# Every F(4,3) plane of a residual convolution kernel in plain float32, image 1's first convolutions as planes too, and one order of steps for each engine

## The chip, the cores and the metric

The kernel runs on the 8 cores of one Trainium2 chip. Each core works on two images of its own and nothing is exchanged. The metric is the device time in microseconds of the slowest core.

## The reference

The input is 16 images of 64 channels by 64 by 64 in float32. `w1`, `w2` are 3x3 convolutions of 64 channels to 64.

```python
for _ in range(3):
    t = relu(conv(x, w1) + b1)
    x = x + (1/3) * (conv(t, w2) + b2)
x = relu(x)
# attention over the pixels, 8 heads of 8 channels
qkv = einsum('oc,bchw->bhwo', qkv_w, x)       # k and v: layer norm per head
kv  = einsum('bhnd,bhne->bhde', k, v) / N
ret = einsum('bhnd,bhde->bhne', q, kv) + x
u   = gelu(o1_w @ ret)
out = gelu(o2_w @ u + x)
```

## The kernel before, in words

**Layout.** A core holds its two images with 128 partitions: 64 channels of the even columns above 64 channels of the odd columns, so that a row of 64 pixels is 32 slots and a 3x3 tap row is two matmuls of 128x128 weights. Padded tiles have a pitch of 33. There are three steps of two convolutions each, step by step for image 0 and image 1 in turn, then the attention part of both.

**First convolution of a step (`CONV0`).** Five chunks of 13 (the last 12) rows, each 3 tap rows x 2 slots. Operands are held as two float32r parts, `x_high` + `x_low` and `w_high` + `w_low`, and each product is made in three passes (high x high, low x high, high x low; `PASSES`), 18 matmuls of 430 (396) columns a chunk. ScalarE makes the high part (L500, L542), VectorE the low part by a subtraction (L798). ScalarE drains the bank through relu into `ts` (L507), GpSimd clears a border column (L464, L465).

**Second convolution (`SPREAD`, `LOW`, `PRODUCT`, `MERGE`, `UPDATE`).** It uses the F(4,3) scheme along the rows: for each half image VectorE turns `ts` into six planes (L685 to L700; "a spread", seven instructions in three pairs of planes), ScalarE copies each pair to a high part (L522), VectorE subtracts the low part (`planes_low`, L816), TensorE multiplies each plane by transformed weights in three passes (12 matmuls of 256 columns a pair), ScalarE drains them to `m` (L534 to L537), VectorE combines them into four output rows `z` (L717 to L726, "a merge"), adds the two end planes (L731, "ends") and adds `z` to `xs` in two chunks (L754, "update"). The last half of image 1 in the last step is a direct convolution instead (`DIRECT`, 36 matmuls of 512 columns), with split operands of its own (L491, L606, L821).

**Attention.** Per chunk of 16 rows: projection (L936), copy and squares on ScalarE (L565, L570), a reduction on VectorE (L829), roots on ScalarE (L577, L580), normalising on VectorE (L762 to L767), outer products (L948), four small folds between TensorE and VectorE (L956 to L964, L775 to L785), then up (L975), gelu, down (L984), add (L844), gelu (L589), store.

**What sets the order.** One list `ORDER` of steps is walked by every engine. Each engine issues its own instructions of each step in that order and waits on counting semaphores, so a step early in the list holds everything behind it on that engine.

## Time and profile before

| | us |
|---|---|
| median of 3 runs (slowest core) | 217.92 |
| lowest, highest | 216.75, 218.03 |
| the profiled execution | 218.08 |
| span of its slowest core | 216.4 |

The profiled execution is 0.16 us above the median, and 1.7 us of it lie outside the span of the slowest core. The page's busy times are shares of the span: TensorE's matmuls 202.2 us (93%), VectorE 175.4 us (81%), ScalarE 117.2 us (54%). A matmul's own duration in the views contains its latency and overlaps the next one, so what one costs in a stream is read from the starts of a group and of the next, not from its duration; the same holds to a smaller degree for VectorE, whose instructions start before the one ahead has ended.

### The profile page before, as it was taken

The page shows a single profiled execution, that of the slowest core. Times are in us where ns is not written, and L with a number is a line of the kernel's source. Part 1 is how long each engine was busy: PE and PEld are TensorE (multiplying, and loading weights), DVE is VectorE, ACT ScalarE, POOL GpSimd, SP SyncE. Part 2 cuts the span into 40 slices and gives each one's busy share as a digit, 9 for nine tenths or more (in the row PEclk, how much of TensorE's full clock was granted, in tenths as well). Part 3 has the DMA queues.
Part 4 walks back from the last instruction along what each step waited for, and adds up shares of the span by engine and source line. Part 5 has one row for each costly group of instructions (what it writes and reads, how often), then busy time and mean ns, then how long its engine had stood idle before and what let it go on. Part 6 is the DMA issues. An engine that isn't in the chain of part 4 may idle for free.

```text
span 216.4 us, 3463 instructions; the slowest of 8 cores (213.2 to 216.4 us)
## 1 busy us (share of the span) xinstructions
PE 202.2 (93%) x1286; PEld 181.8 (84%) x1286; DVE 175.4 (81%) x344; ACT 117.2 (54%) x211; POOL 16.4 (8%) x98
## 2 busy tenths in 40 slices
PE   7799999999999999999999999999859997977992
PEld 5699999999999999999999999999758976753430
DVE  1597999958998888899888988987999998476432
ACT  4519545425445354543555444593579858286363
POOL 8800000000000000000000000000000000000000
PEclk9999999999999999999999999999999997999999
DMA  6950000000000000000000000000000000000234
GB/s 168 172 214 3 0 2 0 3 0 2 0 3 0 0 0 3 2 0 0 3 0 0 3 0 0 0 3 0 3 0 3 0 3 0 0 3 0 97 129 162
DMA packets 2608, 5.29 MB, mean 24 GB/s; under 512 B 288, under 2 KB 288, under 8 KB 2592
## 3 DMA queue, kind: packets, MB, share of 16 engines
q1 hardware_dynamic: 2592, 5.08, 7.8%
q8 instruction: 10, 0.16, 0.3%
q14 instruction: 6, 0.05, 0.1%
HBM read 2.98 MB, written 2.10 MB: 23 GB/s over the span
## 4 chain that ended last, share of the span: by engine, by line
PE 77%; DVE 10%; ACT 8%; issue 3%; DMA 2%; ACTq 0%
PE ps L861 69%; PE ps L984 4%; PE ps L975 3%; DVE std L829 2%; DMA first_w<-in_first_in 2%; ACT squares L570 1%; ACT w_high L478 1%; DVE xs L754 1%; ACT m L565 1%; ACT ts L565 1%; DVE scale L764 1%; DVE w_taps_low L606 1%; DVE planes_low L816 1%; ACT L586 1%; ACT L577 1%
## 5 line engine op out<-in xcount | busy, mean ns | idle before, releaser
L861 PE MATMUL ps<-x_high,w_high 128*128 128x430 f32 (+1 forms) x180 | 40.7, 362 | 1.3 <-ACT x_high L500 1.3
L861 PE MATMUL ps<-x_low,w_high 128*128 128x430 f32 (+1 forms) x180 | 40.2, 359 | 0.0
L861 PE MATMUL ps<-x_high,w_low 128*128 128x430 f32 (+1 forms) x180 | 39.5, 354 | 0.0
L861 PEld LDWEIGHTS ps<-x_high,w_high 128*128 128x128 f32 x180 | 34.0, 193 | 3.0 <-ACT w_high L478 2.0
L861 PEld LDWEIGHTS ps<-x_low,w_high 128*128 128x128 f32 x180 | 34.4, 192 | 1.1
L522 ACT ACTIVATE planes_high<-planes 128x528 fp32r<-128x528 f32 x33 | 21.1, 650 | 25.6 <-DVE planes L693 20.5
L861 PEld LDWEIGHTS ps<-x_high,w_low 128*128 128x128 f32 x180 | 33.7, 188 | 1.1
L507 ACT ACTIVATE ts<-ps,first_w 128x429 f32<-128x429 f32 (+1 forms) x30 | 18.3, 609 | 22.3 <-PE ps L861 21.9
L861 PE MATMUL ps<-planes_high,w_high 128*128 128x256 f32 x132 | 27.7, 291 | 2.2 <-DVE planes_low L816 2.2
L861 PE MATMUL ps<-planes_high,w_low 128*128 128x256 f32 x132 | 27.4, 289 | 0.0
L861 PE MATMUL ps<-planes_low,w_high 128*128 128x256 f32 x132 | 27.3, 288 | 0.0
L816 DVE TENSOR_TENSOR planes_low<-planes,planes_high 128x528 fp32r<-128x528 f32 x33 | 23.2, 704 | 2.4 <-ACT planes_high L522 1.4
L861 PEld LDWEIGHTS ps<-planes_high,w_high 128*128 128x128 f32 x132 | 21.3, 190 | 2.7 <-DVE planes_low L816 2.4
L861 PEld LDWEIGHTS ps<-planes_low,w_high 128*128 128x128 f32 x132 | 20.9, 190 | 0.0
L861 PEld LDWEIGHTS ps<-planes_high,w_low 128*128 128x128 f32 x132 | 20.8, 190 | 0.0
L537 ACT ACTIVATE m<-ps 128x512 f32<-128x512 f32 x22 | 13.0, 594 | 13.8 <-PE ps L861 13.8
L464 POOL MEMSET ts<- 64x13 f32 (+1 forms) x30 | 3.5, 115 | 153.4 <-ACT ts L507 153.4
L685 DVE SCALAR_TENSOR_TENSOR ahead<-ts 128x528 f32<-128x528 f32 x11 | 7.8, 708 | 7.7 <-POOL ts L465 4.3
L688 DVE TENSOR_TENSOR stepped<-ts 128x1056 f32<-128x1056 f32 x11 | 13.8, 1250 | 0.0
L798 DVE TENSOR_TENSOR x_low<-xs,x_high 128x512 fp32r<-128x512 f32 x16 | 10.4, 690 | 2.9 <-ACT x_high L542 2.6
L542 ACT ACTIVATE x_high<-xs 128x512 fp32r<-128x512 f32 x16 | 9.5, 628 | 4.7 <-DVE xs L754 4.7
L844 DVE TENSOR_TENSOR x_stage<-ps,x_stage 128x512 f32<-128x512 f32 x8 | 5.5, 691 | 7.3 <-PE ps L984 7.3
(136 smaller groups left out, 286.9 us busy)
## 6 DMA issues: line engine op xcount, KB each, us to landing
x_stage<-in_x SPq DMA_DIRECT2D x8, 256.0 KB, 7.7
out<-x_stage SPq DMA_DIRECT2D x8, 256.0 KB, 2.3
rest_w<-in_rest_in SPq DMA_DIRECT2D x1, 576.0 KB, 9.0
first_w<-in_first_in SPq DMA_DIRECT2D x1, 289.0 KB, 3.4
```

Source lines behind the costliest of these rows:

```text
L507: nc.scalar.activation(ts[i][:, 1 + first:1 + end, :].rearrange("p r s -> p (r s)"), conv_bank(step)[:, 0:(end - first) * PITCH], ACT.Relu ...
L522: nc.scalar.activation(plane_part[0][h][:, :, pair], planes[h][:, :, pair], ACT.Copy).then_inc(planes_high, 1)
L537: main = nc.scalar.activation(to, taken, ACT.Copy)
L542: nc.scalar.activation(chunk_of(padded(0, i), c), chunk_of(xs[i], c), ACT.Copy).then_inc(x_high, 1)
L685: vec.scalar_tensor_tensor(ahead[:, :, :, :], centre, -4.0, after, ALU.mult, ALU.add).then_inc(differences, 1)
L688: vec.tensor_tensor(stepped.rearrange("p c r w -> p (c r w)"), flat[:, 2 * PITCH:(2 + HALF_ROWS) * PITCH], flat[:, 0:HALF_ROWS * PITCH], A ...
L798: vec.tensor_tensor(chunk_of(padded(1, i), c), source, chunk_of(padded(0, i), c), ALU.subtract).then_inc(x_ready, 1)
L816: vec.tensor_tensor(plane_part[1][h][:, :, pair], planes[h][:, :, pair], plane_part[0][h][:, :, pair], ALU.subtract).then_inc(planes_ready, 1)
L844: vec.tensor_tensor(stage_chunk(i, c), taken, stage_chunk(i, c), ALU.add).then_inc(down_added, 1)
L861: last = mm(to, weights[w_of], pixels[x_of], start=count == 1, stop=count == len(terms) * len(PASSES))
L975: mm(ps[:, UP_BANK[i, c], :], gw[i][:, :], stage_chunk(i, c), start=True, stop=True).then_inc(up_ready, 1)
L984: mm(ps[:, DOWN_BANK[i, c], :], o2_bd[:, :], g[c % 2][:, :], start=True, stop=True).then_inc(down_ready, 1)
```

## The change

It is a new kernel with the same split of the work over the cores. What it does:

- All F(4,3) planes are plain float32: no high and low parts of the planes or of `w2` (L522, L816, L485, L606 for `w2` are gone), one matmul for each plane and slot instead of three.
- The first convolution of image 1, in all three steps, is made by F(4,3) too (`WINOGRAD`): spread from `xs`, products of 264 columns, merge, ends, and a relu from `z` into `ts` (`relu_z`). Image 1's pixels are then not split at all. Image 0's first convolutions stay direct in three float32r passes, except the very first chunk, whose six matmuls are plain float32.
- The last half of image 1 is no longer direct: all 12 halves of the second convolutions are planes.
- `w1` and `w2` come laid out in blocks from the host (768 columns each instead of 576), so splitting `w1` is one instruction on each engine; both are transformed by ten VectorE instructions. `x` comes with a pad column and lands in `xs`. `first_w` is loaded over ScalarE's queue.
- Four tiles of planes, four of `m`, two of `z`; the update is one instruction of 1024 elements a half.
- Each of TensorE, ScalarE and VectorE has a written order of steps of its own.

In step names of the new kernel `prod.k.s.i.h.p` is convolution k (0 first, 1 second), step s, image i, half h, pair of planes p; `spread`, `merge`, `ends` and `drain` count in the same way, `conv.s.i.c` is a chunk of a direct convolution, `update.s.i.h` an update.

```diff
+PLANE_TILES, M_TILES, Z_TILES = 4, 4, 2
...
+WINOGRAD = ((0, 1), (1, 1), (2, 1))
...
+PE_ORDER = steps_of("""
+    conv.0.0.0 conv.0.0.1 conv.0.0.2 prod.0.0.1.1.0 prod.0.0.1.1.1 prod.0.0.1.1.2 prod.0.0.1.0.1 conv.0.0.4
+    prod.0.0.1.0.2 prod.0.0.1.0.0 conv.0.0.3 prod.1.0.0.0.2 prod.1.0.0.0.0 prod.1.0.0.0.1 prod.1.0.0.1.0
...
+DVE_ORDER = steps_of("""
+    w1_planes x_low.0.0.0 x_low.0.0.1 x_low.0.0.2 w1_low rest spread.0.0.1.1 x_low.0.0.3 spread.0.0.1.0
+    merge.0.0.1.1 w2_planes ends.0.0.1.1 spread.1.0.0.0 merge.0.0.1.0 ends.0.0.1.0 spread.1.0.0.1
+    spread.1.0.1.1 merge.1.0.0.0 spread.1.0.1.0 ends.1.0.0.0 update.0.0.0 merge.1.0.0.1 x_low.1.0.0
+    ends.1.0.0.1 x_low.1.0.1 update.0.0.1 merge.1.0.1.0 x_low.1.0.3 ends.1.0.1.0 x_low.1.0.2 merge.1.0.1.1
@@ sync and scalar engine
-            sp.dma_start(first_w[:, :], first_in).then_inc(first_weights, 16)
...
-                    sp.dma_start(stage_chunk(i, c), x[:, i, C1_ROWS * c:C1_ROWS * (c + 1), :]).then_inc(x_in[i][c], 16)
+                    sp.dma_start(whole_rows(xs[i], c), x[:, i, C1_ROWS * c:C1_ROWS * (c + 1), :].rearrange(
+                        "p r s -> p (r s)")).then_inc(x_in[i][c], 16)
                 if i == 0:
...
+            act.dma_start(first_w[:, :], first_in).then_inc(first_weights, 16)
+            for step in ACT_ORDER:
+                kind = step[0]
+                if kind == "w1_high":
+                    act.wait_ge(first_weights, 16)
+                    nc.scalar.activation(w1_part[0].rearrange("p y s o -> p (y s o)"), first_w[:, FIRST_AT["w1"]],
+                                         ACT.Copy).then_inc(w1_high_made, 1)
...
-                elif kind == SPREAD:
-                    act.wait_ge(planes_made, COUNT[step])
-                    h, p = divmod(c, PAIRS)
-                    if COUNT[step] > HALVES * PAIRS:
-                        before = (s, 0) if i else (s - 1, 1)
-                        act.wait_ge(conv_ready, CONV_COUNT[PRODUCT, *before, c])
-                    pair = slice(2 * p, 2 * p + 2)
-                    nc.scalar.activation(plane_part[0][h][:, :, pair], planes[h][:, :, pair], ACT.Copy
-                                         ).then_inc(planes_high, 1)
...
+                elif kind == "drain":
+                    _kind, k, s, i, h, p = step
+                    stage = (k, s, i, h)
+                    act.wait_ge(conv_ready, CONV_READY["prod", *stage, p])
...
+                    n = COLUMNS[k]
+                    to = m[M_TILE[stage]][:, 2 * p:2 * p + 2, 0:n]
+                    bank = CONV_BANK["prod", *stage, p]
+                    if k == 0:
+                        main = nc.scalar.activation(to, ps[:, bank:bank + 2, 0:n], ACT.Copy)
...
+                elif kind == "relu_z":
+                    _kind, s, i, h = step
+                    act.wait_ge(z_ended, Z_ENDED["ends", 0, s, i, h])
+                    if s:
+                        act.wait_ge(differences, 2 * max(SPREADS["spread", 1, s - 1, i, n] for n in range(HALVES)))
+                    act.wait_ge(borders_made, OWN + 1)
+                    nc.scalar.activation(half_of(ts[i], h, PITCH), z[Z_TILE[0, s, i, h]].rearrange(
+                        "p r (c w) -> p r c w", w=PITCH), ACT.Relu, bias=b1_col).then_inc(t_drained, 1)
@@ vector engine
+            def transform_weights(k, raw, factor):
...
+                vec.tensor_tensor(total, first, last_row, ALU.add)
+                link(vec.scalar_tensor_tensor(weighted, last_row, 4.0, first, ALU.mult, ALU.add))
+                vec.tensor_scalar(total, total, -factor / 6, None, ALU.mult)
+                link(vec.tensor_scalar(weighted, weighted, factor / 12, None, ALU.mult))
+                vec.scalar_tensor_tensor(one, middle, -factor / 6, total, ALU.mult, ALU.add)
+                vec.scalar_tensor_tensor(two, middle, factor / 6, total, ALU.mult, ALU.add)
+                vec.scalar_tensor_tensor(three, middle, factor / 6, weighted, ALU.mult, ALU.add)
+                vec.scalar_tensor_tensor(four, middle, -factor / 6, weighted, ALU.mult, ALU.add)
+                vec.tensor_scalar(zero, first, factor / 4, None, ALU.mult)
+                vec.tensor_scalar(five, last_row, factor, None, ALU.mult).then_inc(w_planes_made[k], 1)
...
+                centre, after = (
...
+                dve.wait_ge(differences, 2 * n - 1)
+                vec.tensor_tensor(to[:, :, 0], ahead[:, :, 1], ahead[:, :, 0], ALU.add)
+                vec.tensor_tensor(to[:, :, 1], ahead[:, :, 1], ahead[:, :, 0], ALU.subtract).then_inc(planes_made, 1)
+                dve.wait_ge(differences, 2 * n)
+                vec.scalar_tensor_tensor(to[:, :, 2], stepped[:, :, 1], 2.0, stepped[:, :, 2], ALU.mult, ALU.add)
+                vec.scalar_tensor_tensor(to[:, :, 3], stepped[:, :, 1], -2.0, stepped[:, :, 2],
+                                         ALU.mult, ALU.add).then_inc(planes_made, 1)
+                vec.scalar_tensor_tensor(to[:, :, 4:6], stepped[:, :, 0:2], -4.0, stepped[:, :, 2:4],
+                                         ALU.mult, ALU.add).then_inc(planes_made, 1)
...
+                tile, to = m[M_TILE[stage]], z[Z_TILE[stage]][:, :, 0:width]
+                pluses, minuses = tile[:, 0:4:2, 0:width], tile[:, 1:4:2, 0:width]
+                both = sums[:, :, 0:width]
...
+            def ends(step):
+                stage = step[1:]
+                width = COLUMNS[stage[0]]
+                dve.wait_ge(m_drained, M_DRAINED["drain", *stage, 2])
+                dve.wait_ge(z_made, Z_MADE["merge", *stage])
+                rows = z[Z_TILE[stage]][:, 0:4:3, 0:width]
+                vec.tensor_tensor(rows, rows, m[M_TILE[stage]][:, 4:6, 0:width], ALU.add).then_inc(z_ended, 1)
...
-                rows = chunk_of(xs[i], c).rearrange("p (c r) w -> p r c w", r=FOUR)
-                old = rows if s else stage_chunk(i, c).rearrange("p (c r) w -> p r c w", r=FOUR)
-                new = z.rearrange("p r (c w) -> p r c w", w=SLOTS)[:, :, fours * part:fours * (part + 1)]
-                vec.tensor_tensor(rows, old, new, ALU.add).then_inc(x_updated, 1)
...
+                rows = half_of(padded(xs[i]), h, SLOTS)
+                new = z[Z_TILE[1, s, i, h]][:, :, 0:COLUMNS[1]].rearrange("p r (c w) -> p r c w", w=SLOTS)
+                vec.tensor_tensor(rows, rows, new, ALU.add).then_inc(x_updated, 1)
...
+                if kind == "w1_low":
+                    dve.wait_ge(w1_high_made, 1)
+                    vec.tensor_tensor(w1_part[1].rearrange("p y s o -> p (y s o)"), first_w[:, FIRST_AT["w1"]],
+                                      w1_part[0].rearrange("p y s o -> p (y s o)"), ALU.subtract
+                                      ).then_inc(w1_low_made, 1)
...
-                elif kind == LOW:
-                    h, p = divmod(c, PAIRS)
-                    pair = slice(2 * p, 2 * p + 2)
-                    dve.wait_ge(planes_high, COUNT[step])
-                    vec.tensor_tensor(plane_part[1][h][:, :, pair], planes[h][:, :, pair],
-                                      plane_part[0][h][:, :, pair], ALU.subtract).then_inc(planes_ready, 1)
@@ tensor engine
-            def products(to, terms, parts_ready=()):
...
-                for n, (w_of, x_of) in enumerate(PASSES):
...
-                    for weights, pixels in terms:
-                        count += 1
-                        last = mm(to, weights[w_of], pixels[x_of], start=count == 1,
-                                  stop=count == len(terms) * len(PASSES))
-                return last
...
+                if (s, i, c) == (0, 0, 0):
+                    pe.wait_ge(first_weights, 16)
+                    pe.wait_ge(borders_made, 1)
+                    pe.wait_ge(x_in[i][c], 16)
+                    for n, (r, slot) in enumerate((r, slot) for r in range(K) for slot in range(2)):
+                        at = LEAD + (first + r) * PITCH + slot - 1
+                        last = mm(ps[:, CONV_BANK[step], 0:count], w1_raw[:, r, P * slot:P * (slot + 1)],
+                                  xs[i][:, at:at + count], start=n == 0, stop=n == 2 * K - 1)
...
+            def products(step):
+                _kind, k, s, i, h, p = step
+                stage = (k, s, i, h)
+                if s == 0:
+                    pe.wait_ge(w_planes_made[k], 1)
+                pe.wait_ge(planes_made, PAIRS * (SPREADS["spread", *stage] - 1) + p + 1)
+                for before in CONV_AFTER[step]:
+                    wait_drained(pe, before)
+                tile = planes[PLANE_TILE[stage]]
+                for n in range(2):
+                    plane = 2 * p + n
+                    if k == 0:
+                        to, width, shift = ps[:, CONV_BANK[step] + n, 0:COLUMNS[0]], PITCH, 0
+                    else:
+                        to, width, shift = ps[:, CONV_BANK[step], COLUMNS[1] * n:COLUMNS[1] * (n + 1)], SLOTS, 1
+                    for slot in range(2):
+                        at = PITCH * plane + slot + shift
+                        last = mm(to, w_planes[k][:, plane, P * slot:P * (slot + 1)], tile[:, :, at:at + width],
+                                  start=slot == 0, stop=slot == 1)
+                last.then_inc(conv_ready, 1)
             pe.wait_ge(warm_zeros, 1)
...
-                elif kind == PRODUCT:
-                    if (s, i, c) == (0, 0, 0):
-                        pe.wait_ge(w_ready, 2)
-                    h, p = divmod(c, PAIRS)
-                    pe.wait_ge(planes_ready, COUNT[LOW, s, i, c])
-                    bank_taken(pe, step)
-                    for k in range(2):
-                        plane = 2 * p + k
-                        terms = [([w[:, plane, slot, :] for w in w2_part],
-                                  [part[h][:, :, plane, slot:slot + SLOTS] for part in plane_part])
-                                 for slot in range(2)]
-                        last = products(conv_bank(step)[:, HALF_BANK * k:HALF_BANK * (k + 1)], terms)
-                    last.then_inc(conv_ready, 1)
-                elif kind == DIRECT:
-                    if c == HALF_CHUNKS:
@@ layout of the inputs
+    x = np.pad(x, ((0, 0), (0, 0), (0, 0), (0, 0), (0, PITCH - SLOTS)))
```

**TensorE, step 1 of 3.** Before, the end of image 1's direct first convolution and the start of image 0's products (`planes_high`, `planes_low` are the parts of the planes; w1, w2 the weights):

```order
L861 MATMUL ps<-x_high1,w1_high 128x430 x6
L861 MATMUL ps<-x_low1,w1_high 128x430 x6
L861 MATMUL ps<-x_high1,w1_low 128x430 x6
L861 MATMUL ps<-x_high1,w1_high 128x430 x6
L861 MATMUL ps<-x_low1,w1_high 128x430 x6
L861 MATMUL ps<-x_high1,w1_low 128x430 x6
L861 MATMUL ps<-planes_high0,w2_high 128x256 x2
L861 MATMUL ps<-planes_low0,w2_high 128x256 x2
L861 MATMUL ps<-planes_high0,w2_low 128x256 x2
L861 MATMUL ps<-planes_high0,w2_high 128x256 x2
```

In the change, from the end of image 0's direct convolution through image 1's first convolution as planes:

```order
L829 MATMUL ps<-x_high0,w1_high 128x396 x6
L829 MATMUL ps<-x_low0,w1_high 128x396 x6
L829 MATMUL ps<-x_high0,w1_low 128x396 x6
L850 MATMUL ps<-planes2,w1_planes 128x264 x12
L850 MATMUL ps<-planes3,w1_planes 128x264 x4
L850 MATMUL ps<-planes0,w2_planes 128x256 x4
L850 MATMUL ps<-planes3,w1_planes 128x264 x8
L850 MATMUL ps<-planes1,w2_planes 128x256 x12
L850 MATMUL ps<-planes0,w2_planes 128x256 x8
L850 MATMUL ps<-planes2,w2_planes 128x256 x12
```

Image 1's 90 float32r matmuls have become 24 plain ones of 264 columns, a pair of planes (4 plain matmuls of 256 columns) stands where 12 float32r ones stood, and the products of the two images are interleaved.

**VectorE, the same step.** Before, a spread of image 0's half 1 with the three subtractions, then a merge, ends, update and split of pixels:

```order
L722 SCALAR_TENSOR_TENSOR z<-sums 128x256
L723 SCALAR_TENSOR_TENSOR z<-sums 128x256
L725 TENSOR_TENSOR z<-m11 128x256
L726 SCALAR_TENSOR_TENSOR z<-m11 128x256
L731 TENSOR_TENSOR z<-z,m11 128x2x256
L754 TENSOR_TENSOR xs1<-x_stage1,z 128x4x4x32 x2
L798 TENSOR_TENSOR x_low1<-xs1,x_high1 128x16x32 x2
L717 TENSOR_TENSOR sums<-m00 128x512
L719 SCALAR_TENSOR_TENSOR m00<-m00,sums 128x2x256
L722 SCALAR_TENSOR_TENSOR z<-sums 128x256
L798 TENSOR_TENSOR x_low0<-xs0,x_high0 128x16x32 x2
L685 SCALAR_TENSOR_TENSOR ahead<-ts1 128x528
L688 TENSOR_TENSOR stepped<-ts1 128x1056
L692 TENSOR_TENSOR planes0<-ahead 128x8x33
```

In the change, half 1 of image 0's spread, ends and the next merge of image 1's first convolution:

```order
L645 SCALAR_TENSOR_TENSOR ahead<-ts0 128x528
L648 TENSOR_TENSOR stepped<-ts0 128x1056
L655 TENSOR_TENSOR planes1<-ahead 128x8x33
L656 TENSOR_TENSOR planes1<-ahead 128x8x33
L658 SCALAR_TENSOR_TENSOR planes1<-stepped 128x8x33
L659 SCALAR_TENSOR_TENSOR planes1<-stepped 128x8x33
L661 SCALAR_TENSOR_TENSOR planes1<-stepped 128x8x66
L701 TENSOR_TENSOR z0<-z0,m2 128x2x264
L679 TENSOR_TENSOR sums<-m3 128x528
L681 SCALAR_TENSOR_TENSOR m3<-m3,sums 128x2x264
L688 SCALAR_TENSOR_TENSOR z1<-sums 128x264
L689 SCALAR_TENSOR_TENSOR z1<-sums 128x264
```

The `planes_low` rows are gone; a second kind of spread, merge and ends (the rows of 264 columns, and `stepped<-xs1` for its spread) has come in.

## Rows read from the trace of the kernel before

**Rows 1.** Page: the span; busy us (share of the span) and instructions of each engine

```profile
span 216.4 us, 3463 instructions; the slowest of 8 cores (213.2 to 216.4 us)
PE 202.2 (93%) x1286; PEld 181.8 (84%) x1286; DVE 175.4 (81%) x344; ACT 117.2 (54%) x211; POOL 16.4 (8%) x98
```

**Rows 2.** Chain that ended last: start us, us, what; its first and its longest piece

```profile
0.81 3.43 DMA first_w<-in_first_in
...
7.22 142.76 PE ps L861 x852
```

**Rows 3.** Windows: length, busy (instructions) of PE, PEld, DVE, ACT, POOL, granted clock, DMA share, GB/s

```profile
50.00:100.00 50.00, 50.00 (x311) 49.04 (x310) 44.48 (x81) 25.09 (x46) 2.32 (x20) 1.00 0.00 1
100.00:150.00 50.00, 50.00 (x307) 48.99 (x307) 45.44 (x82) 24.84 (x48) 2.09 (x18) 1.00 0.00 1
177.00:189.00 12.00, 10.06 (x89) 7.83 (x88) 8.03 (x17) 6.11 (x10) 0.00 (x0) 0.86 0.01 1
```

**Rows 4.** Timeline, TensorE: start us, us, instruction; float32r of 256, of 430, plain of 512

```profile
60.19 0.42 PE L861 MATMUL ps<-planes_high,w_low 128*128 128x256 f32 x2
60.44 0.42 PE L861 MATMUL ps<-planes_high,w_high 128*128 128x256 f32 x2
...
12.48 1.32 PE L861 MATMUL ps<-x_high,w_high 128*128 128x430 f32 x6
13.64 1.33 PE L861 MATMUL ps<-x_low,w_high 128*128 128x430 f32 x6
...
205.21 1.88 PE L975 MATMUL ps<-x_stage,gw 128*128 128x512 f32 x4
206.93 1.98 PE L984 MATMUL ps<-g,o_bd 128*128 128x512 f32 x4
```

**Rows 5.** Lines, VectorE: count | busy us, mean ns of one | idle before, releaser

```profile
L816 DVE TENSOR_TENSOR planes_low<-planes,planes_high 128x528 fp32r<-128x528 f32 x33 | 23.2, 704 | 2.4 <-ACT planes_high L522 1.4
L829 DVE TENSOR_REDUCE std<-squares 128x128 f32<-128x896 f32 x8 | 8.5, 1078 | 1.0 <-ACT squares L570 1.0
```

**Rows 6.** Timeline, VectorE: a spread (29.18 on), a merge, ends and update (60.28 on)

```profile
29.18 0.71 DVE L685 SCALAR_TENSOR_TENSOR ahead<-ts 128x528 f32<-128x528 f32 x1
29.81 1.25 DVE L688 TENSOR_TENSOR stepped<-ts 128x1056 f32<-128x1056 f32 x1
30.98 0.42 DVE L692 TENSOR_TENSOR planes<-ahead 128x264 f32<-128x264 f32 x1
33.71 1.51 DVE L816 TENSOR_TENSOR planes_low<-planes,planes_high 128x528 fp32r<-128x528 f32 x2
...
60.28 0.69 DVE L717 TENSOR_TENSOR sums<-m 128x512 f32<-128x512 f32 x1
63.13 0.69 DVE L731 TENSOR_TENSOR z<-z,m 128x512 f32<-128x512 f32 x1
63.86 1.29 DVE L754 TENSOR_TENSOR xs<-x_stage,z 128x512 f32<-128x512 f32 x2
```

**Rows 7.** Timeline, VectorE: attention's constants (35.14 to 38.41), one normalising (174.00 to 175.55)

```profile
35.14 0.22 DVE L633 COPY o_bd<-rest_w 64x64 f32<-64x64 f32 x1
38.41 0.68 DVE L717 TENSOR_TENSOR sums<-m 128x512 f32<-128x512 f32 x1
...
174.00 0.27 DVE L762 TENSOR_TENSOR scale<-ts 128x64 f32<-128x64 f32 x1
175.55 0.27 DVE L762 TENSOR_TENSOR scale<-m 128x64 f32<-128x64 f32 x1
```

**Rows 8.** Loads: the page's issues (KB, us to landing), and VectorE's first use of `rest_w`

```profile
rest_w<-in_rest_in SPq DMA_DIRECT2D x1, 576.0 KB, 9.0
...
12.19 0.15 DVE L613 TENSOR_SCALAR b_third<-first_w 128x1 f32<-128x1 f32 x1 [0.21 <-DMA rest_w<-in_rest_in]
```

**Rows 9.** Windows, VectorE alone: from its last normalising to the end

```profile
197.30:216.40 19.10, 6.72 (x15) 0.98 0.30 110
```

**Rows 10.** Cores: span and mean granted clock, the slower die

```profile
die 1 (median of its cores): 216.0 us, clock 0.991
```

901 lines of the change are left out of this document (430 added, 471 removed).

## The prediction

> **What bounds the kernel now.** I read the page's busy times first, then the chain that ended last, then windows, then starts in the timelines. TensorE is busy 202.2 of 216.4 us, VectorE 175.4 [rows 1]. The chain holds one piece of 142.76 us, 852 matmuls of the convolutions from 7.22 us to 149.99 without a gap [rows 2]; in both windows of 50 us between 50 and 150 TensorE is busy all 50.00, VectorE 44.48 and 45.44, ScalarE about 25 [rows 3]. So TensorE sets the pace of the convolutions, but VectorE has only 5.52 and 4.56 us of slack in 50. ScalarE and GpSimd bound nothing. After that come some 67 us of alternation in the attention, in which each engine waits for the others.
>
> **TensorE, part by part.** Starts give the price in a stream [rows 4]. Float32r of 256 columns: two in 60.44 - 60.19 = 0.25, so 0.127 each. Of 430 columns: six in 1.16, 0.195 each. Plain float32 of 512 columns stands as two records each, four records in 1.72, so 0.86 for one, 1.68 ns a column; 256 columns are then 0.43, 264 are 0.443. That is the low bound; a float32r one of 256 costs 0.02 over its columns at 2.4 GHz, and with that for both records the high bound is 0.47 and 0.483. I take 0.45 and 0.463.
> - Second convolutions: 11 halves x 36 x 0.127 = 50.3 and the direct half 36 x 0.24 = 8.6 become 144 x 0.45 = 64.8. Three parts of a plane cost 0.38, one plain matmul 0.45: plain planes alone lose.
> - Image 1's first convolutions: 15 chunks, 270 float32r matmuls, 52 us, become 72 x 0.463 = 33.3.
> - Image 0's stay: 52 less 0.8 (the first chunk: 18 x 0.195 = 3.5 becomes 6 plain of 429 columns, 4.3).
>
> Before, 163 us; after, 64.8 + 33.3 + 52.8 = 151. TensorE gives back 12 us, between 6 and 16 by the bounds.
>
> **VectorE.** It loses 33 low parts of planes, 23.2 us [rows 5], the 12 low parts of image 1's pixels and the split of `t` (about 9), and most of the weights' splits (about 6). It gains seven more halves of spread, merge and ends. A spread runs from 29.18 to 33.71, in which one low part (0.62) and its wait lie, so 3.8 [rows 6]. Merge and ends run from 60.28 to 63.86, 3.58, of which two waits of 0.1 go where another step stands between: 3.37, and 3.44 with 264 columns. An update of 1024 elements costs as `stepped` does, 30.98 - 29.81 = 1.17, less 0.03.
>
> What VectorE has to do from `rest` (the attention's constants, the first step that needs `rest_w`) to its last normalising: 18 spreads x 3.8 = 68.4; 12 x 3.37 + 6 x 3.44 = 61.1; 12 updates x 1.15 = 13.8; 9 low parts of pixels x 0.62 = 5.6; `w2_planes`, ten instructions at about 0.34 and one small, 3.5; `rest` 3.3 [rows 7]; 8 reductions, 1.0 each in a stream, 8.0 [rows 5]; 8 normalisings x 1.55 = 12.4 [rows 7]; image 0's folds 1.4. Sum 177.5. Adding what lies before and after it, VectorE works some 190 us where it worked 175, TensorE about 190 where it was busy 202. **The bound passes to VectorE**: TensorE's 12 us are no gain in themselves.
>
> **The head.** Before, `first_w` (0.30 MB) has landed at 0.81 + 3.43 = 4.24 us [rows 2] and `rest_w` is first used at 12.19, when 1.93 MB have come [rows 8]: 1.63 MB in some 7.9 us, 206 GB/s. Now 2.16 MB must come (`first_w` 0.39, image 0 with its pad 1.08, `rest_w` 0.69), at that rate 1.1 us more, so 13.3; I take 13.9, since image 1's chunks can now run beside the last of it. `first_w` is alone in ScalarE's queue, but shares the engines with `x`: between 4.8 and 6.8 (3.4 us for 289 KB before). VectorE has then 6.2 us to do (ten instructions on `w1`, three low parts, `w1_low`), ends by about 12 and waits for `rest_w` in any case, so either value costs nothing. Six plain matmuls of the first chunk on TensorE end long before `w1_low`. GpSimd sheds six large memsets and adds small ones: no one waits for it. ScalarE adds six `relu_z` of about 1.15 and six wider drains and sheds 33 high parts; at half load, nothing.
>
> **Waits that are left.** Following the orders with these prices, VectorE stands still in four places. `merge.0.1.1.1` needs drains of products that TensorE's order puts behind `prod.1.1.0.1.1`: 1.3. `merge.1.2.0.0` and its ends, where two products of 1.8 separate the drains: 1.2. `merge.1.2.1.0` in the last half, 1.0. The normalisings of image 1 wait for four squares and four roots on ScalarE, 1.0. Together 4.5; the bounds are 0, and 10% of the stretch, 18, which is what VectorE stands still now [rows 3]. I take 4.5, nearer the low end, because TensorE has some 13 us of slack there and two images' work to choose from.
>
> **The tail.** From the last normalising to the end 19.1 us pass now, with VectorE busy 6.72 [rows 9]: outer product, four folds each behind an up or down of image 0, then four ups, four downs, add, gelu, store. The same steps stand there in the change, on the same banks' waits; between 17 (folds not behind ups) and 21 I keep 19.1.
>
> **Sum:** 13.9 + 177.5 + 4.5 + 19.1 = 215.0 us of span, plus 1.7 outside it, 216.7, against 218.08 of the profiled execution; that one is 0.16 above the median, so 216.5 for the median.
>
> **Rivals.**
> - *VectorE keeps fed and the head shrinks* (0.22). No waits (-4.5), `rest_w` as early as before (-1.7): 210.3; with the tail at 17, 208. For it: each engine has an order of its own, and there are four tiles of planes. Against: the turn of the last half has only image 0's attention to fill it.
> - *The engines wait in turn* (0.12), the slower side. Place: image 1's last step, where spread from `xs`, products, drain, merge, ends, `relu_z`, spread from `ts`, products, merge, update form one chain that was direct matmuls without VectorE for its first half. Price: each turn costs a spread's first pair (2.5), a pair of products (1.8), a drain (0.7) in which VectorE has nothing; two images cover one such turn, not two. With waits at today's 18 in place of 4.5 the time is 230; from waits of 8 on, the kernel is slower than 220. Against it: the steps of image 0 do stand between them in the orders.
> - *The clock* (0.06). From 177 to 189 us TensorE was busy 10.06 of 12.00, in small matmuls with gaps, and its granted clock was 0.86, so part of that stretch was at 1.2 GHz; in the windows where it was busy all the time it was 1.00 [rows 3]. With gaps in the convolutions such dips may come there: 151 us at 0.86 are 25 more, less the slack of 13, so 228.
> - *Plain matmuls have another price than their columns* (0.08): at 0.43, 4 us less for TensorE and some 2 for the whole, 214.5; at 0.47 with weights not hidden, 3 more, 219.5.
> - The main case (0.52) has 212 to 222 as its own range.
>
> The Trainium skill, "TensorE: Matmul & The Clock Gate", Part 1, states a peak-current limit: once three cores of a die run dense matmuls, its clock falls to 13/16. Here eight cores ran them, and the slower die's mean granted clock was 0.991, with 1.00 where TensorE was busiest [rows 3, 10]; by the trace the rule doesn't hold for float32r in this kernel. No row shows a long stream of plain float32 on eight cores, so it keeps a chance of 0.03 within the clock rival; by it 151 us would be 186 and the time, estimated, 239.
>
> **Chances.** About 1% (2.2 us) is what a measurement of this kernel can tell from no change. Faster, below 215.7: 0.16 of the main case, 0.20 of the first rival, 0.02 of the last, 0.38. Slower, above 220.1: 0.08 of the main case, 0.12, 0.06 and 0.02, so 0.28. Within 1%: 0.34. The predicted time is the main case's 216.5. The range 208 to 225 takes in the first rival and the near half of the second and leaves out the clock.
>
> **What would show it.** In the new profile VectorE should be busy about 188 to 192 us and stand in front of TensorE in the chain of waits through the convolutions; TensorE's convolutions should show gaps of 10 to 15 us in all. A plain matmul of 256 columns should follow the next in 0.43 to 0.47. VectorE's first instruction on `rest_w` should start near 13.9, its last normalising end near 196. It is wrong if VectorE's sum is under 185 or over 195, if its waits between are over 8 us, if the granted clock falls in the products, or if the tail is not 17 to 21.

## The result, and the profile after

The changed kernel takes 222.05 us (median; 220.69 to 222.21 without the one execution at 239.73), the old one beside it 217.74: a ratio of 1.0185, 95% interval 1.0124 to 1.0247. It is slower, by some 4 us, where 216.5 and a time within 1% of the old one were forecast. (In some executions, of the old kernel too, two to eight of the cores had a mean granted clock of 0.79 to 0.90 and the time was 227 to 249 us; they are in the medians but not in the ratios and comparisons, and make up eight of the ten executions of `e9_fill_attention` and `e10_order`, against one of seven of the old kernel beside them; whether filling makes them more frequent is not settled.)

The page of the slowest core, and the spans of the slowest and the fastest:

```profile
span 220.5 us, 2946 instructions; the slowest of 8 cores (213.2 to 220.5 us)
PE 197.8 (90%) x1010; PEld 161.4 (73%) x1010; DVE 187.9 (85%) x372; ACT 93.9 (43%) x159; POOL 9.7 (4%) x78
PEclk9999999999999999999979999999999557859888
...
core 3: 220.5 us, clock 0.933
core 4: 213.2 us, clock 0.963
```

VectorE went from 175.4 to 187.9 us of work [rows 1] and TensorE's clock, which stood at 1.00 through the old kernel's convolutions and at 0.86 in one stretch behind them, now falls to a half there (the digits 5 on the page are 1.2 GHz). The cores lie 7.3 us apart, where the old kernel's profiled execution had 213.2 to 216.4. The windows of core 3, to be read beside [rows 3] and [rows 9] (us; busy and count of TensorE, its weight loads, VectorE, ScalarE, GpSimd; granted clock; DMA share, GB/s):

```profile
50.00:100.00 50.00, 48.80 (x233) 43.10 (x232) 49.42 (x92) 18.68 (x32) 1.78 (x14) 1.00 0.00 1
100.00:150.00 50.00, 47.40 (x241) 42.11 (x240) 47.94 (x88) 19.24 (x33) 1.78 (x14) 0.97 0.00 1
165.00:170.00 5.00, 0.28 (x2) 0.00 (x0) 4.86 (x11) 0.75 (x2) 0.00 (x0) 1.00 0.00 0
170.00:175.00 5.00, 3.76 (x32) 3.52 (x32) 4.78 (x9) 2.89 (x5) 0.00 (x0) 0.56 0.01 3
175.00:180.00 5.00, 4.01 (x51) 3.88 (x52) 4.89 (x7) 4.08 (x8) 0.00 (x0) 0.50 0.00 0
196.56:220.50 23.94, 18.74 (x84) 8.18 (x84) 6.73 (x16) 8.94 (x15) 0.00 (x0) 0.86 0.24 88
```

TensorE no longer fills its windows and VectorE almost does: the shift came. But TensorE runs out of work: from 165.28 to 171.17 us it stands still, and what follows runs at 1.2 GHz. TensorE's timeline on core 3 (start, duration; two records are one plain matmul), and two rows of the old kernel at full clock:

```profile
154.75 10.53 PE L850 MATMUL ps<-planes,w_planes 128*128 128x256 f32 x48
171.17 3.76 PE L879 MATMUL ps<-kvw,x_stage 64*128 64x112 f32 x32 [5.89 <-issue]
177.97 3.76 PE L879 MATMUL ps<-kvw,x_stage 64*128 64x112 f32 x32 [0.87 <-issue]
192.69 3.78 PE L924 MATMUL ps<-x_stage,gw 128*128 128x512 f32 x4
207.32 5.40 PE L924 MATMUL ps<-x_stage,gw 128*128 128x512 f32 x8 [0.55 <-DVE gw L753]
```

```profile
189.71 1.19 PE L936 MATMUL ps<-kvw,x_stage 64*128 64x112 f32 x16
193.10 1.98 PE L975 MATMUL ps<-x_stage,gw 128*128 128x512 f32 x4 [1.12 <-DVE gw L785]
```

Two ups took 1.98 us and take 3.78; 32 projection matmuls, 2 x 1.19 before, take 3.76. Between such small matmuls the old kernel had image 1's direct convolutions, and stood at full clock there (window and timeline of its core 5):

```profile
170.00:175.00 5.00, 5.00 (x24) 4.18 (x23) 4.88 (x9) 2.97 (x8) 0.23 (x2) 1.00 0.00 0
```

```profile
173.81 1.59 PE L861 MATMUL ps<-x_high,w_taps_low 128*128 128x512 f32 x6
181.97 2.93 PE L861 MATMUL ps<-x_high,w_taps_high 128*128 128x512 f32 x6
184.70 1.70 PE L861 MATMUL ps<-x_low,w_taps_high 128*128 128x512 f32 x6
```

The last two rows show more. Behind small matmuls with gaps (busy 3.38 of the 5 us from 177 on) the old kernel fell to half clock too, 0.50 from 182 to 184 us, where six matmuls of the direct convolution took 2.93. While that convolution ran, the clock came back: the next six took 1.70, and from 186 to 189 us the clock was 1.00.

I split what follows the first spread into four stretches, on all eight cores (least to most, us): **S** from VectorE's first spread (`planes<-ahead`) to the end of its last update (`xs<-xs,z`), **N** from there to the end of the last normalising, **M** from there to the copy of image 1's map (`gw<-ps`), **E** from there to the last add. About 3.8 us of gelu and store follow. The blank stretches of the old kernel hold other steps and are not compared.

| us | first spread starts | S | N | M | E |
|---|---|---|---|---|---|
| before | | | | 7.31 to 7.32 | 7.87 |
| changed | 16.62 to 18.99 | 160.1 to 162.2 | 14.2 to 16.1 | 9.13 to 10.25 | 8.34 to 9.91 |
| changed, slowest core | 18.23 | 162.2 | 16.12 | 10.25 | 9.88 |

Candidates for the lost time were these: **A**, TensorE's clock; **B**, the new order of the last steps; **H**, the loads at the head, which spread the cores.

### The profile page after: what moved, and what is told of

It is laid out like the page before. It is cut to its first block, busy times and chain, and to the rows that moved or that the text cites. A ratio compares the mean times of both kernels' runs of the same rounds, so it can differ in the third digit from the quotient of the medians.

```text
span 220.5 us, 2946 instructions; the slowest of 8 cores (213.2 to 220.5 us)
## 1 busy us (share of the span) xinstructions
PE 197.8 (90%) x1010; PEld 161.4 (73%) x1010; DVE 187.9 (85%) x372; ACT 93.9 (43%) x159; POOL 9.7 (4%) x78
## 4 chain that ended last, share of the span: by engine, by line
PE 57%; DVE 25%; issue 10%; ACT 3%; DMA 3%; DVEq 0%; POOL 0%
PE ps L850 23%; PE ps L829 14%; PE ps L924 5%; PE ps L879 5%; PE ps L933 4%; PE ps L892 3%; DMA first_w<-in_first_in 3%; PE ps L817 3%; DVE m L681 3%; DVE ahead L645 2%; DVE sums L679 2%; DVE planes L661 2%; DVE z L701 2%; DVE xs L710 2%; DVE planes L656 1%
## 5 line engine op out<-in xcount | busy, mean ns | idle before, releaser
L850 PE MATMUL ps<-planes,w_planes 128*128 128x256 f32 (+1 forms) x432 | 96.2, 381 | 1.2 <-DVE planes L656 1.2
L850 PEld LDWEIGHTS ps<-planes,w_planes 128*128 128x128 f32 x432 | 80.9, 188 | 15.0 <-DVE planes L656 1.6
L829 PE MATMUL ps<-x_high,w_high 128*128 128x430 f32 (+1 forms) x84 | 19.9, 374 | 2.4 <-DVE x_low L777 2.4
L829 PE MATMUL ps<-x_low,w_high 128*128 128x430 f32 (+1 forms) x84 | 19.4, 369 | 0.0
L829 PEld LDWEIGHTS ps<-x_high,w_high 128*128 128x128 f32 x84 | 15.9, 193 | 4.5 <-issue 3.2
L879 PE MATMUL ps<-kvw,x_stage 64*128 64x112 f32 x128 | 12.6, 368 | 6.9 <-issue 6.8
L829 PE MATMUL ps<-x_high,w_low 128*128 128x430 f32 (+1 forms) x84 | 18.4, 354 | 0.0
L829 PEld LDWEIGHTS ps<-x_low,w_high 128*128 128x128 f32 x84 | 16.6, 198 | 0.6
L829 PEld LDWEIGHTS ps<-x_high,w_low 128*128 128x128 f32 x84 | 15.9, 190 | 0.5
L710 DVE TENSOR_TENSOR xs<-xs,z 128x1024 f32<-128x1024 f32 x12 | 14.6, 1220 | 0.1
```

What stands on the lines that cost most here:

```text
L710: vec.tensor_tensor(rows, rows, new, ALU.add).then_inc(x_updated, 1)
L829: last = mm(ps[:, CONV_BANK[step], 0:count], w1_part[w][:, r, slot, :], x_part[x][i][:, at:at + count], start=n == 0, stop=n == len(terms) ...
L850: last = mm(to, w_planes[k][:, plane, P * slot:P * (slot + 1)], tile[:, :, at:at + width], start=slot == 0, stop=slot == 1)
L879: last = mm(ps[:, bank + q, FREE * n:FREE * (n + 1)], pixels[half, P * n:P * (n + 1)], kvw[half].rearrange("p t h d -> p (t h d)"), start= ...
```

## The experiments

**1. Filling the two long gaps.** Plain products that nobody reads, so that TensorE does not stand still before image 0's last first convolution and before the attention.

```diff
+                if step == ("conv", 2, 0, 0):
+                    fill(8, 7)
+                if step == ("project", 0, 3):
+                    pe.wait_ge(proj_taken, PROJ_TAKEN["squares", 0, 0])
+                    fill(12, 4)
```

> The new kernel with TensorE's two longest gaps of its convolution phase filled: 8 plain matmuls of 256 columns (3.4 us) before conv.2.0.0 and 12 (5.2 us) before project.0.3, into banks nobody reads. They do no work of the kernel. Theory A (the starved TensorE falls to 1.2 GHz just before the attention, and the alternating tail then runs on it): the granted clock between 170 and 200 us, 0.53 to 0.78 in the new kernel, comes to 0.9 or more, eight projections' records cost 1.1 us in place of 1.88, and the slowest core's span falls from about 220 to 213 to 216; spans of the cores lie closer. Rival B (the tail is longer because of its order, the clock only goes with it): clock up or not, the stretch from the last normalising to the end stays 22 to 24 us and the time stays within 1% of 222. Rival C (VectorE is the bound up to the end): no change, or later by what the fillers overrun.

222.69 us, ratio 1.02 (1.0147 to 1.0252): nothing won. The slowest core's timeline:

```profile
166.90 5.34 PE L856 MATMUL ps<-w_planes 128*128 128x256 f32 x24
172.95 2.04 PE L888 MATMUL ps<-kvw,x_stage 64*128 64x112 f32 x32 [0.71 <-issue]
179.02 3.76 PE L888 MATMUL ps<-kvw,x_stage 64*128 64x112 f32 x32 [1.86 <-issue]
193.68 3.78 PE L933 MATMUL ps<-x_stage,gw 128*128 128x512 f32 x4
```

The first projections behind the filling run at full clock, those 6 us later do not: from 175 to 180 us TensorE was busy 2.13 of 5.00, and from 180 to 185 us, busy all the time, it had 0.50. So the long gap before the attention was only the first of several; theory A in its narrow form (the long gaps alone) fell, and N, M and E were about as long as before (14.4 to 15.7, 9.3 to 10.2, 8.3 to 9.9).

**2. Plain planes alone, in the old kernel.** Its second convolutions with plain planes and `w2`, all else (order, image 1's direct convolutions) as it was.

```diff
-                        terms = [([w[:, plane, slot, :] for w in w2_part],
-                                  [part[h][:, :, plane, slot:slot + SLOTS] for part in plane_part])
-                                 for slot in range(2)]
-                        last = products(conv_bank(step)[:, HALF_BANK * k:HALF_BANK * (k + 1)], terms)
+                        for slot in range(2):
+                            last = mm(to, w2_part[0][:, plane, slot, :], planes[h][:, :, plane, slot:slot + SLOTS],
+                                      start=slot == 0, stop=slot == 1)
```

> The kernel before with one part of the change alone: its F(4,3) planes and w2 plain float32, no high and low parts of them, four plain matmuls a pair of planes in place of twelve. Order, direct convolutions and everything else as before. By the prices of the prediction TensorE, which bounds there, pays 132 x 0.44 = 58 for 396 x 0.127 = 50.3: 6 to 9 us slower (224 to 227) with VectorE down to about 150 us busy. If the low parts on VectorE had been a hidden bound before, it is instead equal or faster.

223.59 us, ratio 1.0252 (1.0221 to 1.0284); cores 219.3 to 221.8 in the profiled execution, clocks 0.992 to 1.000. Where TensorE sets the pace, three float32r matmuls of a plane are cheaper than one plain one, as priced, and all eight cores kept their clock with 58 us of plain products among the float32r ones. The Trainium skill's peak-current limit, weighed ahead ("TensorE: Matmul & The Clock Gate", Part 1, 13/16 for a die), appears in none of this run's clocks; it does in those of runs 4 to 7 and 10 below.

**3. `x_low` of image 0 on GpSimd**, to take 8 us from VectorE.

```diff
+                    nc.gpsimd.tensor_tensor(whole_rows(x_part[1][i], c), whole_rows(xs[i], c),
+                                            whole_rows(x_part[0][i], c), ALU.subtract).then_inc(x_ready, 1)
```

> The new kernel with all 12 low parts of image 0's pixels on GpSimd in place of VectorE (0.62 us each there, 7.4 us in all). If VectorE bounds the convolutions, the last ends and update come 3 to 6 us earlier and the time falls by 2 to 6 us, unless GpSimd is much slower (over 1.5 us each), when TensorE waits before conv.1.0.x and conv.2.0.x. If TensorE (or the chain between the two) bounds them, nothing falls. By theory A the larger share of idle TensorE keeps the clock low in the tail, so the tail stays 22 to 24 us.

228.08 and 228.32 us, ratio 1.0464 (1.0423 to 1.0506); two more executions, 242.69 and 246.01, had a low clock. VectorE has 12 instructions fewer and is busy 194.7 us, not 187.9. Timeline of VectorE and GpSimd on core 0:

```profile
66.81 1.66 POOL L449 TENSOR_TENSOR x_low<-xs,x_high 128x528 fp32r<-128x528 f32 x1 [3.53 <-ACT x_high L476]
67.21 1.55 DVE L698 SCALAR_TENSOR_TENSOR z<-sums 128x256 f32<-128x256 f32 x1
68.68 0.41 DVE L699 SCALAR_TENSOR_TENSOR z<-sums 128x256 f32<-128x256 f32 x1
68.71 1.56 POOL L449 TENSOR_TENSOR x_low<-xs,x_high 128x528 fp32r<-128x528 f32 x1 [0.23 <-POOL x_low L449]
69.02 1.53 DVE L701 TENSOR_TENSOR z<-m 128x256 f32<-128x256 f32 x1
```

An instruction of 0.41 us takes 1.53 when it starts inside one of GpSimd's: it waits until that ends. The 8.2 us taken from VectorE came back as 15.0, 1.25 for each subtraction of 0.70 that it was spared. The Trainium skill, "SBUF — State Buffer", section "Who interferes with whom", has this as a lock on a shared pair of ports, held for a whole instruction, and these rows agree. A subtraction of this kind handed to GpSimd is not taken from VectorE.

**4. to 6. Filling all gaps; the head; both.** `fill_all` adds 22 fillers in twos and fours between attention steps; `head` moves one load.

```diff
         def _(sp):
+            sp.dma_start(first_w[:, :], first_in).then_inc(first_weights, 16)
             for i in range(OWN):
...
         def _(act):
-            act.dma_start(first_w[:, :], first_in).then_inc(first_weights, 16)
...
+            FILL = {("outer", 0, 1): (2, 0), ("project", 1, 1): (4, 0), ("fold", 0, 1): (1, 0), ("fold", 0, 2): (1, 0),
+                    ("fold", 0, 3): (4, 0), ("outer", 1, 3): (2, 0), ("up", 0, 3): (1, 6), ("fold", 1, 2): (1, 6),
+                    ("fold", 1, 3): (1, 6), ("up", 1, 1): (2, 6), ("up", 1, 3): (1, 6), ("down", 1, 1): (2, 6)}
+                if step in FILL:
+                    fill(*FILL[step])
```

> The changed kernel with work for TensorE that nobody reads in its gaps from 105 us to the end: 8 plain 256-column products before image 0's last first convolution, 12 before the second pair of image 0's projections (these 20 as in the run before), and 22 more in twos and fours between the projections, outer products and folds, in banks that nobody reads then. Only the filling is added. Theory A (the clock is what lengthens the end): the granted clock of 165 to 197 us is 0.95 or more instead of 0.79 to 0.84, the two projections of 3.76 us take about 2.0, the four ups of 3.78 about 1.9, the slowest core's last normalising to its end takes 20 to 21 us instead of 23.9, and the median time falls from 222 to 218 to 220. Rival B (the order of the last steps is what lengthens it): the clock comes back too, but the end still takes 23 to 24 us. Rival C (the fillers themselves are in the way): over 222.

> The changed kernel with the first weights issued first on SP's queue, as in the kernel before, instead of on ScalarE's beside it. Theory H (the spread of their landing, 5.3 to 8.1 us over the cores in the changed kernel, is carried through VectorE to the end, and the slowest core is one of the late ones): VectorE's first operation on the weights starts at 3.5 to 5 us on every core, but the rest of the weights (used from 12.1 us where the engine comes to them early) then is waited for, so that the first spreading starts at 16.5 to 17.5 on every core instead of 16.6 to 19.0; the slowest core ends 1 to 2 us earlier, the median is 220 to 221. Rival (the head is swallowed by later waits): 222, with the last normalising at 195 to 196.6 as before.

> Both edits together. If each gain is on the path of the slowest core they add: 216 to 218.5, the spans of the cores within 3 us of each other. If they share one cause, it is no better than the better of the two.

Filling all: 221.21 us. On die 0 (cores 0 to 3) of all nine executions the mean clock is 0.996 and the cores' spans 214.8 in the mean, against 217.0 at 0.948 on die 0 of the changed kernel. All eight cores have N = 13.9 and M = 8.46, to a hundredth; E is 9.72, since the eight fillers of the last steps were in the way. So theory A holds once all gaps are filled. The gain did not reach the median, because this chip's die 1 (cores 4 to 7) granted only 0.97 from 17 to 165 us (S = 163.8 to 164.8 there, 160.2 to 162.1 on die 0). Taken apart, that mean is full clock with five drops to 0.81, of 3 to 6 us each, while TensorE is busy all the time, as here on core 4:

```profile
86.00:90.00 4.00, 4.00 (x16) 3.29 (x15) 4.00 (x9) 1.21 (x2) 0.00 (x0) 0.81 0.00 0
```

0.81 is neither of the two levels, 1.2 and 2.4 GHz, but 13/16 of the upper one. Die 1 has such drops in the profiles of `e6_head` and `e8_drop_low` too, which have no filling, and die 0 has none. It is the value of the limit named in run 2. Why it strikes that die of that chip, and there in pieces, is open.

The head: 220.37 us, ratio 1.0157 (1.0073 to 1.024). VectorE's first operation on the weights starts at 3.9 to 4.6 us on all cores. In the changed kernel (cores 1 and 3):

```profile
5.28 0.43 DVE L576 TENSOR_TENSOR sums<-first_w 128x256 f32<-128x256 f32 x1 [4.07 <-DMA first_w<-in_first_in]
7.37 0.43 DVE L576 TENSOR_TENSOR sums<-first_w 128x256 f32<-128x256 f32 x1 [6.16 <-DMA first_w<-in_first_in]
```

The first spread starts at 17.2 to 18.3 instead of 16.6 to 19.0, slightly later than expected at either end. The overlap of the intervals proves no gain of the median; on die 0, which kept out of the drops, the slowest core has 218.2 to 218.6 us in the four executions, against 218.9 to 220.5 in the changed kernel.

Both: 219.99 us; on die 0 the spans are 213.5 to 214.8 in five of its six executions, where filling alone had a slowest core of 215.1 to 217.7 on that die, so the two gains add there. A window of core 3 beside that of the changed kernel's above:

```profile
170.00:175.00 5.00, 5.00 (x72) 4.36 (x73) 4.96 (x9) 4.06 (x7) 0.00 (x0) 1.00 0.01 3
```

**7. to 9. Which engine sets the convolutions?** In the third step, VectorE's `x_low` cut to 8 columns (4 instructions, not the eight that the expectation names; all but 8 columns of each low part is left out), then TensorE's third pass left out, then both.

```diff
+                    taken = slice(0, 8 if s == 2 else C1_ROWS * PITCH)
...
+                passes = PASSES[:2] if s == 2 else PASSES
```

> The changed kernel with the eight subtractions that make the low parts of x in the third step cut to 8 columns each (left out: the low parts of the last step's input; 4 of image 0 have 528 columns and 0.70 us each, image 1 has none). VectorE loses 2.5 us of work between 130 and 160 us and TensorE none. Theory D (VectorE sets the convolutions' end): the last normalising comes 2 to 2.8 us earlier on each core and the median is 219 to 220. Rival (TensorE sets it, or the two wait for each other in turn): under 1 us, 221 to 222.

> The changed kernel with the third of the three passes of image 0's first convolution left out in the third step (5 chunks, 6 products of 430 columns each, 0.19 us each: TensorE loses 5.5 us between 105 and 120 us, VectorE none; left out is the product of x's high part and the weights' low part). The run with 2.7 us less on VectorE left the stretch from the first spreading to the last update at its 160.2. Theory T (TensorE sets the third step and VectorE only looks full): the stretch falls by 3 to 5.5, to 155 to 157 on cores with a full clock. Rival D2 (both are full: what one loses the other holds): it falls by under 1, to 159.2 to 160.2.

> Both cuts together: VectorE loses 2.7 us and TensorE 5.5 in the third step. By rival D2 (two full engines) the stretch falls by 2 to 2.7, to 157.5 to 158.2, where neither cut alone moved it. By theory T it is where the cut of TensorE alone left it, or up to 1 us under that.

S at its least and in the median: changed 160.1 and 161.0; VectorE's cut 160.2 (die 0: 160.2 to 161.7); TensorE's cut 160.6 and 160.7; both 157.9 and 159.1. The times, 221.9 (ratio 1.0244, 1.0148 to 1.0339), 220.97 and 220.47 us (the last two of one execution each; a second of both cuts, 233.85, had a low clock), say no more. Windows from 100 to 160 us of the changed kernel (core 4), of TensorE's cut (core 7) and of both (core 2):

```profile
100.00:160.00 60.00, 57.31 (x294) 50.41 (x293) 58.82 (x107) 27.31 (x48) 1.79 (x14) 1.00 0.00 1
```

```profile
100.00:160.00 60.00, 53.65 (x265) 46.26 (x264) 59.07 (x108) 27.84 (x49) 1.76 (x14) 0.97 0.00 1
```

```profile
100.00:160.00 60.00, 53.93 (x272) 46.06 (x270) 58.99 (x113) 28.13 (x49) 1.76 (x14) 1.00 0.00 1
```

and one of VectorE's cut (core 3):

```profile
130.00:140.00 10.00, 10.00 (x46) 8.45 (x45) 8.76 (x19) 4.25 (x7) 0.30 (x2) 1.00 0.01 2
```

TensorE without its 5.5 us only has more gaps; VectorE without its 2.7 us waited for drains instead (0.42 and 0.61 us in the 10 us from 130 on, busy 8.76 there, with TensorE busy all 10); without both the stretch gives 2. Rival D2 holds: both engines are full, and neither alone sets the time. The best core met the forecast for both cuts, the median lay 1 us above it; it is one execution's eight cores.

**10. and 11. Filling the attention alone; the order of the last steps.** `e9` is both edits of run 6 without the last eight fillers (34 of 42 are left, one less of each than the expectation says), `e10` that with the steps at the end ordered like the old kernel's.

```diff
-    fold.0.2 fold.0.3 outer.1.3 up.0.1 up.0.0 outer.1.2 outer.1.1 down.0.1 down.0.0 outer.1.0 up.0.3 up.0.2
-    fold.1.0 down.0.3 fold.1.1 down.0.2 fold.1.2 fold.1.3 up.1.1 up.1.0 up.1.3 up.1.2 down.1.1 down.1.0
+    fold.0.2 fold.0.3 outer.1.3 up.0.1 up.0.0 outer.1.2 outer.1.1 down.0.1 outer.1.0 up.0.3 fold.1.0 down.0.0
+    fold.1.1 up.0.2 fold.1.2 down.0.3 fold.1.3 down.0.2 up.1.1 up.1.0 down.1.1 down.1.0 up.1.3 up.1.2
```

> The changed kernel with the first weights issued first on SP and the filling as far as the outer products of image 1 alone: 35 of the 43 products; the 8 in the last steps, of which the steps behind them had to wait for 1.4 us, are gone. If the clock stays up once it is up: from the last add's side, the second map to the last add takes 8.3 us (as on the cores of the changed kernel whose clock was 1.00 there) instead of 9.7, last normalising to map 8.0 to 8.5; the spans are 1 to 1.5 us under those of both edits together, 212.5 to 213.5 on a die that keeps its clock through the convolutions, and the median 216 to 219 with the other die. Rival: without the last fillers the clock falls again before the last ups, the last part takes 9.9, and nothing is won.

> The run before with the last steps in an order like that of the old kernel: down and up of image 0 each between two folds of image 1, the last outer product ahead of the second down, and image 1's ups and downs in pairs of two instead of four and four. Rival B (order costs 1.3 us in the folds and 0.5 in the last part; by the old kernel's 7.3 and 7.9 against 8.46 and 8.34 at full clock): last normalising to map 7.0 to 7.6, map to last add 7.9, 1 to 1.8 us under the run before. Theory A in its strict form (all that is longer was the clock): no difference beyond 0.3 us.

`e9` (236.91 us): on the six cores of its profile with a clock over 0.99, spans 212.0 to 214.2, N = 13.9, M = 7.82, and E = 8.34 on four of them but 9.88 and 9.99 on two. The ups of cores 0 and 3:

```profile
200.34 3.86 PE L940 MATMUL ps<-x_stage,gw 128*128 128x512 f32 x8 [0.55 <-DVE gw L753]
```

```profile
200.98 5.40 PE L940 MATMUL ps<-x_stage,gw 128*128 128x512 f32 x8 [0.55 <-DVE gw L753]
```

Behind two adjacent folds, in which TensorE waits 0.78 and 0.55 us, the clock falls on some cores and not on others; the changed kernel shows the same two durations. The two cores left out, 4 and 5, stood at 0.81 from 12 to 172 us (span 234.9 and 234.3), while cores 6 and 7 of the same die stood at 1.00 through the convolutions (cores 4 and 6):

```profile
20.00:170.00 150.00, 150.00 (x629) 132.67 (x628) 127.76 (x241) 49.91 (x85) 4.85 (x38) 0.81 0.00 1
20.00:170.00 150.00, 147.66 (x732) 130.47 (x732) 147.26 (x278) 60.16 (x105) 4.62 (x36) 1.00 0.00 1
```

The fall comes some 90 us before the first filler of that execution and costs 20 us. It is the value of that limit again, here on two cores of a die and not on all four.

`e10`: the two executions in which all cores kept their clock took 214.71 and 214.82 us, ratio 0.9852 (0.9802 to 0.9902), the first version here faster than the old kernel, by 1.5%. The other two took 235.71 and 236.5; the median of all four is 225.26.

```profile
span 213.0 us, 3082 instructions; the slowest of 8 cores (211.8 to 213.0 us)
PEclk9999999999999999999999999999999999999999
```

M is 7.52 and E 8.67 on all eight cores: 16.19, against 16.16 in `e9` at full clock. The order gives nothing by itself (rival B's 1 to 1.8 us did not come); what it does is leave no core with 9.9.

**12. The same without filling.**

```diff
-                if step in FILL:
-                    fill(*FILL[step])
```

> The version that beat both kernels (head, filling, order; spans 211.8 to 213.0 on all eight cores) without its filling: the head and the order of the last steps alone. Theory A (the clock carries the largest share): the granted clock of 165 to 197 us is again 0.65 to 0.83, last update to last normalising takes 14.2 to 16.2 instead of 13.9, last normalising to map 8.5 to 9.5 instead of 7.5, the spans spread again over 213 to 219 and the median is 218.5 to 220.5. Rival B (order and head carry the gain): spans within 1 us of the filled version's, the median 215 to 216.5.

219.08 us over ten executions, ratio 1.0061 (1.0027 to 1.0094). In the profiled one, spans 213.1 to 217.7, N 14.2 to 16.2, M 8.9 to 10.0, E 8.67 on all cores. Core 7:

```profile
165.00:170.00 5.00, 0.26 (x2) 0.29 (x4) 4.96 (x10) 0.99 (x2) 0.00 (x0) 0.59 0.00 0
170.00:175.00 5.00, 4.80 (x56) 4.56 (x57) 4.76 (x9) 3.33 (x5) 0.00 (x0) 0.50 0.01 3
```

On that core N and M are 16.18 and 9.97 us where `e10` has 13.88 and 7.52, which is all of the 4.7 us between the two slowest cores. So of the 6.8 us between the changed kernel (221.6, mean of three executions) and `e10` (214.8, mean of two), 4.3 are the filling, that is the clock, and 2.5 the head and the order. The runs were on different chips; the old kernel beside them took 217.74, 218.01 and 217.85 us.

## Why the prediction was wrong, by its own steps

- **TensorE's convolutions, 163 to 151 us.** Right. A plain matmul of 256 columns took 10.53 / 24 = 0.439 us (forecast 0.45), and run 2 showed that plain planes alone lose. (Image 0's first convolutions are written as 52 "less" 0.8; it is more, and the sum has it so, 52.8.) TensorE's gaps are 1.2 and 2.6 us in the windows from 50 to 150 and 5.89 in one piece behind, 9.7 where 10 to 15 were forecast.
- **VectorE's sum, 177.5 us, busy 188 to 192.** Nearly right: 187.9 busy, 175.15 of them between `rest` (13.17 us) and the end of the last normalising (196.56); the sum is 2.3 high, the waits, forecast 4.5, are 8.2: 4.5 up to the last update and 3.7 behind it, in the stretch N at low clock. Together 183.4 against 182.0.
- **"The bound passes to VectorE".** Half right. It fills 49.42 of the 50 us from 50 on, but cutting its work alone moved nothing; both engines are at their limit.
- **The head, 13.9 us.** `rest` began at 13.17, 0.7 early on the slowest core. The sentence "either value costs nothing" failed: where `first_w` lands late (7.37 us and more; up to 8.1, forecast 4.8 to 6.8), VectorE never waits for `rest_w`, and all later work is late with it. That is 2 us between cores (first spread 16.62 to 18.99), and the metric takes the slowest. The sum was made for one core and was silent on the other seven.
- **Last normalising near 196.** 196.56 on the slowest core, and that agreement is luck: a slow N (16.12, 13.88 at full clock) was hidden by a sum 2.3 and a head 0.7 too high.
- **The tail, 19.1 us, 17 to 21.** This step failed. "The same steps stand there in the change", so the old time was kept; it was 23.94. At full clock M, E and the end give 7.82 + 8.34 + 3.8 = 20.0 (`e9`), so the clock costs 4.0 here, and 2.2 more in N. The other 0.9 is not settled: the old-like order of `e10` did not bring it back (M and E 16.19 together, 16.16 in `e9`, 15.18 in the old kernel). Over the forecast span of 215.0 the slowest core has 5.5 us: 4.8 here, 1.4 in VectorE's stretch, less the 0.7 of the head.
- **The clock rival** (0.06, 228 us) had the mechanism and the wrong place and price: it looked for dips in the convolutions. One came there (110 to 120 us, 0.83); the costly ones came where the convolutions now leave TensorE idle while VectorE finishes. [rows 3] showed it before: 0.86 from 177 to 189 us with gaps between small matmuls. What the old kernel had against it, read from the timelines and tested only by the fillings, was long work of TensorE between the attention's steps, image 1's direct convolutions; the change removed them, and the forecast counted only the time that they took.
- **The peak-current rival** (0.03). Not in the old or the changed kernel's profile, both at 1.00 in TensorE's busiest windows, so it has no part in these 4 us. But its value, 0.81, stands in other traces: in drops of 3 to 7 us on die 1 of one chip (runs 4 to 7), and for 160 us on cores 4 and 5 in `e9`, where the span was 234.9. The price forecast for it, 239, is near the 236 that such executions took.
- **The signs of being wrong.** Three of those that the prediction names came: waits over 8 us, a clock that falls in the convolutions, a tail outside 17 to 21.

The main case gave the mechanism of the convolutions; the missing 4 to 5 us were in a stretch that was carried over unchanged. That 222.05 lies inside 208 to 225 is luck of a wide range: what lengthened the tail was counted in no case but the clock rival, and there elsewhere.

## What to carry to other kernels

When a change takes work off TensorE, ask not only whether that work was the bound, but what clock the work behind it had because of it: a stretch carried over unchanged keeps its price only if TensorE is as busy ahead of it. Work that nobody reads in the gaps bought back 4.3 us of 219 here, where two gaps filled bought nothing; and two of the four executions of that kernel took 236 us, so the gain is that of the executions at full clock. Price the slowest of the cores, not a typical one: a load that lands at 5.3 on one core and at 8.1 on another costs what the later one costs, once the engine behind it is full.

## What the runs showed of the hardware

- TensorE's clock fell to half with small gaps too: in `e1_fill` (core 6) TensorE was busy 2.13 us in 5.00, the longest gap 1.86, and the next 5 us, all busy, ran at 0.50. Four ups behind the same folds, with the same gaps of 0.78 and 0.55 us, took 3.86 us on core 0 and 5.40 on core 3 of one execution (`e9`).
- A GpSimd subtraction of 128x528 took 1.5 us (0.70 on VectorE) and held a VectorE instruction that began inside it from 0.41 to 1.53 us.
- `first_w`, issued on its own queue beside `x`, was first used 5.3 to 8.1 us after the start over the eight cores; issued first on `x`'s queue, 3.9 to 4.6.
- A third level, 0.81, lies between the two. On die 1 of one chip it came in pieces of 3 to 7 us in the convolutions of the changed kernel's variants (mean clock 0.97 from 17 to 165 us in `e5_fill_all`); on cores 4 and 5 of another it stood from 12 to 172 us (`e9`). The old kernel and `e3_plain_alone` kept 1.00 through their convolutions on all eight cores. No run explains when it comes. It need not take a whole die: over their spans cores 4 and 5 of `e9` had 0.861 and 0.871, cores 6 and 7 0.994 and 0.992.
